# Four pieces in front instead of five: the load window of the last two tiles in a graph-convolution kernel

## Chip, cores and metric

The kernel runs on all 8 cores of one Trainium2 chip. Every core works on its own rows of the graph, and the time is the device time, in microseconds (us), of the slowest of the eight. The kernel before takes 224.44 us (median of two runs).

## What is computed

```python
# x (8192, 256) fp32, adj (8192, 8192) fp32 of zeros and ones, W (256, 256), b (256,)
h   = maximum(layernorm(x), 0)
A   = (adj != 0)
deg = sum(A, axis=0)                    # by column
out = x + (A @ (h @ W + b)) / deg[:, None]
```

Each core gives 1024 rows of the output. For these it needs the 1024 rows of `adj` (for `A @ h`) and the 1024 columns of `adj` (for `deg`), which overlap in one block. That is 1024 x 8192 values for the rows and 1024 x 7168 for the rest of the columns, in fp32, beside the whole of `x`.

## The kernel before

The kernel computes `z = A @ h` first, with TensorE, and multiplies by `W` afterwards. Its loads all go out on one queue, that of SyncE (SP in the profile), in an order that `load_order` writes down:

- first stage: `x` in pairs of batches, `adj` rows in 32 chunks of 1 MB (`row`), and every second batch one load of 1 MB of columns (`col`). VectorE (DVE) turns the rows into one-byte flags (`make_mask`), TensorE multiplies them.
- second stage: the rest of the 21 `col` loads. They hold the columns that belong to the first six of the core's eight output tiles. VectorE counts their nonzeros with an accumulating operation (`count`).
- third stage: the columns of tile 6 in seven pieces of 1024 columns, 512 KB each (`piece`, called P0 to P6 here), and the columns of tile 7 in nine pieces (`last`, called L0 to L8): five of 1024 columns, then 768, 512, 512 and 256. For P0 to P6 and L0 to L6 VectorE makes flags and ScalarE (ACT) sums them (`make_ring_flags`, `make_last_flags`, `sum_flags`); L7 and L8 are counted by VectorE alone. After L8 the last degree is reduced and inverted, tile 7 is finished (`finish`), and its output stored.

Rows, `col` loads and P0 to P6 go into a ring of seven slots (`adj_ring`), L0 to L8 into the memory of `h_parts`, which is free once TensorE is done. A landing is seen through a semaphore that reaches its value when the whole of a transfer has arrived.

How far the loads run ahead is set by waits in `sync_program`. In the first two stages a load waits until its slot is free (line 256). In the third stage there are other waits beside this one. The adj loads are numbered 0 to 59, and P0 is number 53:

- P0 to P3, which are below `WINDOW` in both kernels, wait for the landing of load 50, 50, 51 and 51 (line 260). In the kernel before P4 is below it too and waits for load 52, the last `col` load.
- the other pieces of tile 6 wait for the load that stands `WINDOW` in front of them (line 262).
- L0 to L8 wait for the piece that stands `WINDOW` in front of them, in the ring (line 273) or among themselves (line 275).

So in the kernel before a piece goes out when the fifth in front of it has landed: four are still on their way at that moment, and with the new one it is five. Behind L8 the same queue issues three stores: tiles 0 to 5, tile 6 and tile 7 (line 281), each after a wait for `finish` of its tiles (line 280).

Of the kernel before, what the change touches and what calls it, by code (L numbers as in the profile page):

```python
# [58 lines left out]
LAST_SUMMED = len(LAST_PARTS) - 2  # L59
SUMS = 1 + max(RING_PIECES, len(LAST_PARTS))  # L60
COL_GAP = 9 * R
WINDOW = 5

ROW_PITCH = P * ROW_GROUPS * R + 9 * R
PAIR = 2
# [47 lines left out]
def build_program():  # L113
# [21 lines left out]
    with ctx:  # L135
# [74 lines left out]
        def cols_from(load):  # L210
            start, length = col_starts[load], col_lengths[load]
            return cols[start:start + P * length].rearrange("(p w) -> p w", p=P)
# [16 lines left out]
        def adj_loaded(n):  # L229
            return s_adj[n % SLOTS], 16 * (n // SLOTS + 1)  # L230
# [12 lines left out]
        def sync_program(sp):  # L243

            n = 0
            for load in order:
# [10 lines left out]
                piece = n - (len(adj_order) - RING_PIECES)  # L257
                if 0 <= piece < WINDOW:

                    sp.wait_ge(*adj_loaded(n - piece - 3 + piece // 2))  # L260
                elif piece >= WINDOW:
                    sp.wait_ge(*adj_loaded(n - WINDOW))
                if load[0] == "row":
# [7 lines left out]
            for k, (first, length) in enumerate(zip(LAST_FIRST, LAST_PARTS)):  # L271
                if k < WINDOW:
                    sp.wait_ge(*adj_loaded(n - WINDOW + k))
                else:
                    sp.wait_ge(s_last[k - WINDOW], 16)
                sp.dma_start(last_in[:, first:first + length], cols_from(("last", k))).then_inc(s_last[k], 16)
# [352 lines left out]
```

## Time and profile before

| what | value |
|---|---|
| median of two runs | 224.44 us (224.11 to 224.77) |
| the profiled execution, whole | 225.28 us |
| its span on the slowest core, core 2 | 224.2 us |
| its spans on the eight cores | 221.3 to 224.2 us |
| data read by that core, and rate over the span | 71.57 MB, 324 GB/s |

The span is the time from a core's first to its last instruction. The profiled execution took 225.28 us, so 1.1 us lie outside the span of its slowest core; it is 0.84 us above the median. Times inside the profile are us from the span's start. A load's "time to landing" runs from its issue on the queue to the arrival of its last part. The "DMA share" is the mean busy share of the core's 16 DMA engines. "SPq" is the queue of SyncE, where a wait of a load shows.

### The profile page before, as it was taken

Reading aid. Unit: us, or ns where it says so; the run is one execution under the profiler, and the core shown is the slowest. Engines: PE = TensorE matmul, PEld = TensorE weight load, DVE = VectorE, ACT = ScalarE, POOL = GpSimd, SP = SyncE. Lnnn points to the kernel's source line nnn. Section 1 sums busy time; section 2 is a strip of 40 time slices with the busy share of each in tenths; the row PEclk is TensorE's granted clock in tenths of the full one; section 3 lists DMA queues with packets and bytes.
Section 4 is the critical chain, followed back from the end, with each engine's and each line's share of the span. In section 5 each row is a group of like instructions: output and inputs, shape, how many; then the busy total and the mean of one; then the engine's idle time right before and its main releaser. Section 6 shows DMA issues by size and latency. Waiting matters only on the chain.

```text
span 224.2 us, 2514 instructions; the slowest of 8 cores (221.3 to 224.2 us)
## 1 busy us (share of the span) xinstructions
PE 155.5 (69%) x688; PEld 72.5 (32%) x688; DVE 154.7 (69%) x336; ACT 81.1 (36%) x147; POOL 37.3 (17%) x23
## 2 busy tenths in 40 slices
PE   0007999999999899899898989999985960000000
PEld 0002444444444344344343434444434840000000
DVE  0366975794777679487658858995667785697554
ACT  0064752551455275052314505325013000008764
POOL 1003422113032130303303121251300000000000
PEclk9999999999999999999999999999997995555555
DMA  5999999999999999999999999999999999899995
GB/s 149 279 317 326 338 343 338 355 311 354 330 348 327 345 343 351 330 345 329 324 341 327 348 355 323 360 330 336 345 345 343 329 345 339 280 292 300 346 332 182
DMA packets 12319, 72.77 MB, mean 325 GB/s; under 512 B 1297, under 2 KB 2450, under 8 KB 4498
## 3 DMA queue, kind: packets, MB, share of 16 engines
q1 hardware_dynamic: 12160, 72.36, 96.3%
q10 hardware_dynamic: 146, 0.26, 0.4%
q8 instruction: 5, 0.08, 0.1%
q14 instruction: 8, 0.07, 0.1%
HBM read 71.57 MB, written 1.05 MB: 324 GB/s over the span
## 4 chain that ended last, share of the span: by engine, by line
DMA 83%; DVE 8%; issue 5%; ACT 3%; DVEq 0%; SPq 0%; ACTq 0%
DMA adj_ring<-rows 54%; DMA adj_ring<-cols 21%; DMA h_parts<-cols 4%; DMA x_own<-x 4%; DVE mask L417 2%; ACT own_flags L359 2%; DVE stats L384 1%; DVE flags L432 1%; DVE veps L394 1%; ACT L300 1%; DVE mv L391 0%; DVE mask L481 0%; DVE rstd L407 0%; DVE newt L405 0%; DVE newt L402 0%
## 5 line engine op out<-in xcount | busy, mean ns | idle before, releaser
L561 PE MATMUL ps_z<-mask,h_parts 128*128 128x512 fp8e5 x512 | 117.9, 384 | 2.8 <-POOL h_parts L292 2.7
L561 PEld LDWEIGHTS ps_z<-mask,h_parts 128*128 128x128 f16 x512 | 50.1, 99 | 66.9 <-issue 9.7
L417 DVE TENSOR_SCALAR mask<-adj_ring 128x2048 uint8<-128x2048 f32 x32 | 47.4, 1483 | 28.2 <-DMA adj_ring<-rows 28.2
L292 POOL TENSOR_TENSOR h_parts<-h_full,h_parts 128x1024 f16<-128x1024 f32 x16 | 36.6, 2285 | 120.9 <-ACT h_parts L321 120.9
L432 DVE TENSOR_SCALAR_CACHE_REDUCE flags<-adj_ring 128x2048 uint8<-128x2048 f32 (+1 forms) x24 | 48.2, 2019 | 12.1 <-DMA adj_ring<-cols 12.0
L550 PE MATMUL ps_count<-mask,ones 128*128 128x512 fp8e5 x128 | 33.7, 386 | 21.1 <-DVE mask L417 21.1
L310 ACT ACTIVATE h_full<-x_ring,shift,rstd 128x256 f32<-128x256 f32 x56 | 29.1, 589 | 41.5 <-DVE shift L410 41.5
L359 ACT ACTIVATE own_flags<-mask 128x1024 bf16<-128x1024 fp8e5 (+2 forms) x14 | 14.1, 1007 | 35.8 <-DVE mask L473 33.5
L550 PEld LDWEIGHTS ps_count<-mask,ones 128*128 128x128 f16 x128 | 12.2, 98 | 37.4 <-issue 24.0
L384 DVE BATCH_NORM_STATS2 stats<-x_ring 128x6 f32<-128x256 f32 x56 | 19.6, 413 | 0.0
L321 ACT ACTIVATE h_parts<-h_full 128x1024 f16<-128x1024 f32 x16 | 16.9, 1057 | 1.9
L300 ACT ACTIVATE root<-rvar 128x4 f32<-128x4 f32 x16 | 3.3, 205 | 34.0 <-DVE rvar L396 33.8
L384 DVE BATCH_NORM_STATS2 stats<-x_own 128x6 f32<-128x256 f32 x8 | 2.8, 413 | 9.3 <-DMA x_own<-x 9.3
L328 ACT ACTIVATE own_flags<-mask 128x1024 bf16<-128x1024 fp8e5 x8 | 8.3, 1042 | 0.0
L481 DVE TENSOR_SCALAR mask<-h_parts 128x1024 uint8<-128x1024 f32 (+2 forms) x7 | 4.5, 636 | 4.1 <-DMA h_parts<-cols 4.1
L394 DVE TENSOR_SCALAR veps<-mv 128x4 f32<-128x4 f32 x16 | 5.8, 364 | 1.7
L473 DVE TENSOR_SCALAR mask<-adj_ring 128x1024 uint8<-128x1024 f32 x7 | 4.9, 693 | 2.8 <-DMA adj_ring<-cols 2.8
L391 DVE BATCH_NORM_AGGREGATE mv<-stats 128x2 f32<-128x6 f32 x64 | 5.9, 155 | 0.1
L310 ACT ACTIVATE h_full<-x_own,shift,rstd 128x256 f32<-128x256 f32 x8 | 4.2, 590 | 4.0 <-DVE shift L410 4.0
L402 DVE SCALAR_TENSOR_TENSOR newt<-root 128x4 f32<-128x4 f32 x16 | 4.4, 274 | 1.7 <-ACT root L300 1.7
L300 ACT ACT_TABLE_LOAD x1 | 1.3, 1283 | 11.8 <-DVE rvar L396 11.8
L575 PE MATMUL ps_spare<-w_sb,x_ring 128*128 128x256 f32 x16 | 5.4, 474 | 0.0
(30 smaller groups left out, 46.8 us busy)
## 6 DMA issues: line engine op xcount, KB each, us to landing
adj_ring<-rows SPq DMA_DIRECT2D x32, 1024.0 KB, 24.2
adj_ring<-cols SPq DMA_DIRECT2D x21, 1024.0 KB, 19.5
x_ring<-x SPq DMA_DIRECT2D x7, 1024.0 KB, 26.1
adj_ring<-cols SPq DMA_DIRECT2D x7, 512.0 KB, 7.8
h_parts<-cols SPq DMA_DIRECT2D x5, 512.0 KB, 8.1
x_own<-x SPq DMA_DIRECT2D x1, 1024.0 KB, 8.1
out<-x_own SPq DMA_DIRECT2D x1, 768.0 KB, 4.5
h_parts<-cols SPq DMA_DIRECT2D x2, 256.0 KB, 5.5
```

The lines of the kernel that those rows point to most:

```text
L292: nc.gpsimd.tensor_tensor(h_lo[:, g:g + BATCH, :], h_full[:, batch % 2, :, :], h_hi[:, g:g + BATCH, :], ALU.subtract).then_inc(s_lo, 1)
L300: nc.scalar.activation(root[:, g:g + BATCH], rvar[:, g:g + BATCH], ACT.Sqrt).then_inc(s_root, 1)
L310: last = nc.scalar.activation(h_full[:, batch % 2, i, :], x_at(batch)[:, i, :], ACT.Relu, bias=shift[:, g:g + 1], scale=rstd[:, g:g + 1])
L321: nc.scalar.activation(h_hi[:, g:g + BATCH, :], h_full[:, batch % 2, :, :], ACT.Copy).then_inc(s_hi, 1)
L328: nc.scalar.activation(own_flags[:, 0, :], mask[:, t, :].bitcast(FP8), ACT.Copy, accum_out=deg_parts[:, t, 0:1]).then_inc(s_own, 1)
L359: nc.scalar.activation(own_flags[:, k % 2, 0:length], flags_at.bitcast(FP8), ACT.Copy, accum_out=deg_parts[:, t, 1 + part:2 + part]).then_ ...
L384: last = nc.vector.bn_stats(stats[:, batch % 2, i, :], x_at(batch)[:, i, :])
L394: ln_step(nc.vector.tensor_scalar(veps[:, g:g + BATCH], mv[:, g:g + BATCH, 1], LN_EPS, None, ALU.add))
L417: nc.vector.tensor_scalar(mask[:, g:g + ROW_GROUPS, :].rearrange("p g r -> p (g r)"), adj_ring[:, n % SLOTS, 0:ROW_GROUPS * R], 0.0, float ...
L432: last = nc.vector.tensor_scalar(flags[:, n % 2, at:at + length], adj_ring[:, k % SLOTS, at:at + length], 0.0, None, ALU.not_equal, ALU.ad ...
L550: nc.tensor.matmul(ps_count[ih][:, :], ones[:, :], moving(g, ih), start=(g == 0), stop=(g == GROUPS - 1))
L561: last = nc.tensor.matmul(ps_z[fh][ih][:, :], h_part[:, h_slot(g), fh * P:(fh + 1) * P], moving(g, ih), start=(g == 0 and h_part is h_hi), ...
```

## The change

The constant `WINDOW` goes from 5 to 4.

```diff
-WINDOW = 5
+WINDOW = 4
```

It is read in two loops of `sync_program`:

```python
piece = n - (len(adj_order) - RING_PIECES)
if 0 <= piece < WINDOW:
    sp.wait_ge(*adj_loaded(n - piece - 3 + piece // 2))
elif piece >= WINDOW:
    sp.wait_ge(*adj_loaded(n - WINDOW))
...
if k < WINDOW:
    sp.wait_ge(*adj_loaded(n - WINDOW + k))
else:
    sp.wait_ge(s_last[k - WINDOW], 16)
```

P0 to P3 keep their waits. P4 waits for P0 instead of load 52, P5 for P1, P6 for P2, L0 for P3, and so on to L4, which waits for L0 instead of P6, and L8, which waits for L4 instead of L3. Twelve loads thus wait for one landing more. No operation, no buffer and no byte is added or taken away.

## Rows read from the trace of the kernel before

**Rows 1.** Spans and granted clock of the slowest and the fastest core

```profile
core 2: 224.2 us, clock 0.905
core 7: 221.3 us, clock 0.899
```

**Rows 2.** Page: busy time by engine; GB/s in 40 slices of 5.6 us

```profile
PE 155.5 (69%) x688; PEld 72.5 (32%) x688; DVE 154.7 (69%) x336; ACT 81.1 (36%) x147; POOL 37.3 (17%) x23
GB/s 149 279 317 326 338 343 338 355 311 354 330 348 327 345 343 351 330 345 329 324 341 327 348 355 323 360 330 336 345 345 343 329 345 339 280 292 300 346 332 182
```

**Rows 3.** Chain that ended last: shares; pieces of its end (start, us, what)

```profile
DMA 83%; DVE 8%; issue 5%; ACT 3%; DVEq 0%; SPq 0%; ACTq 0%
...
198.67 7.64 DMA adj_ring<-cols
...
206.38 8.77 DMA h_parts<-cols
...
216.08 1.16 ACT own_flags L359 x2
```

**Rows 4.** Waits of SyncE's queue: us in total, times, longest

```profile
SPq L260 <- DMA adj_ring<-cols: 14.0, 3, 10.9
SPq L273 <- DMA adj_ring<-cols: 5.8, 5, 1.5
```

**Rows 5.** Core 2 by windows: engines, clock, DMA share and rate last

```profile
core 2: us, PE busy (x) PEld busy (x) DVE busy (x) ACT busy (x) POOL busy (x), PEclk, DMA share, GB/s
160.00:185.00 25.00, 19.46 (x82) 13.22 (x79) 19.11 (x20) 3.04 (x6) 0.00 (x0) 0.93 1.00 339
...
192.00:196.00 4.00, 0.00 (x0) 0.00 (x0) 2.45 (x4) 0.00 (x0) 0.00 (x0) 0.50 0.82 259
...
202.00:216.00 14.00, 0.00 (x0) 0.00 (x0) 8.58 (x18) 9.99 (x18) 0.00 (x0) 0.50 1.00 335
216.00:220.00 4.00, 0.00 (x0) 0.00 (x0) 2.60 (x6) 3.73 (x7) 0.00 (x0) 0.50 0.91 317
```

**Rows 6.** VectorE's timeline: operations that waited for a landing (start, us, operation, idle before)

```profile
189.79 1.22 DVE L432 TENSOR_SCALAR_CACHE_REDUCE flags<-adj_ring 128x1024 uint8<-128x1024 f32 x1 [1.57 <-DMA adj_ring<-cols]
...
193.47 2.29 DVE L432 TENSOR_SCALAR_CACHE_REDUCE flags<-adj_ring 128x2048 uint8<-128x2048 f32 x1 [1.31 <-DMA adj_ring<-cols]
...
196.29 2.29 DVE L432 TENSOR_SCALAR_CACHE_REDUCE flags<-adj_ring 128x2048 uint8<-128x2048 f32 x1 [0.52 <-DMA adj_ring<-cols]
...
198.78 2.29 DVE L432 TENSOR_SCALAR_CACHE_REDUCE flags<-adj_ring 128x2048 uint8<-128x2048 f32 x1 [0.20 <-DMA adj_ring<-cols]
...
217.73 0.69 DVE L481 TENSOR_SCALAR mask<-h_parts 128x1024 uint8<-128x1024 f32 x1 [0.17 <-DMA h_parts<-cols]
```

**Rows 7.** Timeline of SyncE's queue: P4, P5, L8, first and last store

```profile
198.67 0.33 SPq L266 DMA_DIRECT2D adj_ring<-cols  x1
...
199.97 0.33 SPq L266 DMA_DIRECT2D adj_ring<-cols  x1
...
216.44 0.33 SPq L276 DMA_DIRECT2D h_parts<-cols  x1
...
216.86 0.40 SPq L281 DMA_DIRECT2D out<-x_own  x1
...
222.49 0.33 SPq L281 DMA_DIRECT2D out<-x_own  x1
```

**Rows 8.** DMA issues: count, KB each, us to landing; then tile 7's store

```profile
adj_ring<-rows SPq DMA_DIRECT2D x32, 1024.0 KB, 24.2
adj_ring<-cols SPq DMA_DIRECT2D x7, 512.0 KB, 7.8
out<-x_own SPq DMA_DIRECT2D x1, 768.0 KB, 4.5
...
h_parts<-cols SPq DMA_DIRECT2D x1, 128.0 KB, 3.9
...
DMA to landing us min/median/max: 1.7/1.7/1.7
```

## The prediction

> **What bounds the kernel now.** I read the spans first: the slowest core takes 224.2 us and the fastest 221.3 us [rows 1], so nothing here is far from the others, and core 2 sets the time. Then the busy times and the data rate: no compute engine is busy for more than 69% of the span, while the rate stands at 311 to 360 GB/s from the third slice to the last but one, but for a dip to 280, 292 and 300 GB/s in slices 35 to 37 (190.6 to 207.4 us) [rows 2]. The chain of waits says the same in another way: 83% of the span is DMA, and DVE has 8% and ACT 3% [rows 3]. The kernel is bound by the stream of its loads. What the change can do must therefore come through that stream, or through what follows its last landing.
>
> The change acts from 198.7 us on. There the chain consists of landings that release issues: a piece issued at 198.67 us lands 7.64 us later, this releases the issue of one at 206.38 us, which lands after 8.77 us, and only then, from 216.08 us, do ACT's sums take over for the end [rows 3]. The queue of SyncE shows it too: line 260 waits 14.0 us in three waits, line 273 waits 5.8 us in five [rows 4]. That the chain goes through the waits doesn't yet mean that they cost anything. A wait on a landing delays the stream only if the engines have nothing left to do meanwhile, and this is what the DMA share tells: from 202 to 216 us, with five pieces in flight, it is 1.00 at 335 GB/s. With the deep queue of 1 MB loads before, from 160 to 185 us, it was 1.00 at 339 GB/s [rows 5]. So the window of five costs at most 4 GB/s in 339, about 1%, or 0.2 us of these 14 us.
>
> **What the change does to the issues.** It removes no operation and adds none: 12 loads, P4 to P6 and L0 to L8, are issued one landing later. The landing of P0 releases P5 at 199.97 us and that of L3 releases L8 at 216.44 us [rows 7]. Between these two lie ten landings, so one comes every 16.47 / 10 = 1.65 us. P4, now issued at 198.67 us, will go out at about 199.97 us (1.3 us later), each of the full pieces about 1.65 us later than now, and L8 when L4 has landed, at about 217.7 us (DVE's flags of L4 start at 217.73 us after a wait on it [rows 6]), 1.3 us later. What is late next is a load's own arrival, and I take it in three places.
>
> **Full pieces.** At an issue, four pieces are unlanded now and three after. A piece issued fourth in line is due 4 x 1.65 = 6.6 us after its issue. Does it need less than that? The upper bound is what a piece takes now, 7.8 us [rows 8]; the lower bound is a transfer with nothing in front, 1.7 us for the 128 KB store of tile 7 [rows 8]. The nearest evidence is how the time goes with the amount in flight. Seven loads of 1 MB (7.3 MB) took 24.2 us, 3.3 us for each MB; five pieces (2.6 MB) take 7.8 us, 3.0 us for each MB [rows 8]. The time falls in proportion, with no fixed part left over; four pieces, 2.1 MB, should then take 2.1 x 3.0 = 6.3 us, less than the 6.6 us that are there. I take 0 us for the full pieces. If a piece kept its 7.8 us, a landing would come every 7.8 / 4 = 1.95 us, 0.30 us more than now, and 12 of them would cost 3.6 us; that is the upper end.
>
> **The last piece.** L8 is issued at 216.44 us and lands 3.9 us later, at 220.3 us [rows 7, 8]. After the change it goes out at 217.7 us, so 2.6 us are left for it if the end isn't to move. By the store's 1.7 us it has them, by its present 3.9 us it would be 1.3 us late. But the 3.9 us are spent behind L4 to L7, of which L4 will have landed, and the store stands nearer to a load with little in front. L5 to L7 hold 0.39 + 0.26 + 0.26 MB, 0.92 MB together, which is 2.7 us at 339 GB/s [rows 5], and L8 stands behind them in either kernel. I take 0 us, with 0 to 1.3 us as the bounds.
>
> The Trainium skill has a price for this in DMA: Bandwidth & Descriptors, section "Anatomy of one DMA — SWDGE (gpsimd) path": about 2.0 us fixed, most of it the receipt of the last write, and the bytes over 436 GB/s. For L8 that would be an estimate of 2.3 us against the 2.6 us that are left, and for a full piece 3.2 us against 6.6 us; the sum by it would be 0 us as well, though with only 0.3 us to spare for L8. It is written for another issuing path than the one used here, and no row shows a load with nothing in front of it.
>
> **What stands behind L8 on the queue.** The three stores. The first goes out at 216.86 us, right behind L8, and takes 4.5 us [rows 7, 8]; it will go out at about 218.1 us and land by 222.6 us if all of its shift is passed on. The store of tile 7 is issued at 222.49 us and takes 1.7 us, which ends the span at 224.2 us [rows 7, 8]. The first store's cover is thus the tail of degree arithmetic; without it the last store would queue behind it for 0.1 us. Since the first store now waits behind the loads anyway, I take 0 us, bounds 0 and 0.2 us. ScalarE's sums of the last flags start from the landing of L2, at 216.08 us [rows 3]; they follow the landings, which I don't move.
>
> **What could be gained.** A load has landed when the slowest of its parts has, and the rows show that the parts are uneven. Load 50 landed just before 193.47 us, and loads 51 and 52, 2.1 MB or 6.2 us of work at 339 GB/s, were not yet landed. Yet the DMA share from 192 to 196 us is 0.82 at 259 GB/s [rows 5, 6]: some of the 16 DMA engines had already run dry while the slowest held the landing back. While they were idle, the landings sped up: a megabyte every 3.68 us before (189.79 to 193.47 us), then 2.82 and 2.49 us [rows 6], where the even rate is 1.05 MB / 339 GB/s = 3.1 us. So holding the fast ones back let the slow one catch up by (3.1 - 2.82) + (3.1 - 2.49) = 0.9 us. A narrower window could do a little more of that, and 0.9 us is its upper end. From 216 to 220 us the share is 0.91 [rows 5], so the engines do finish unevenly at the end and something is there to be had, 0.09 x 4 = 0.36 us if it were all evened out. Against this, with a share of 1.00 in the window before [rows 5], the fast engines hardly reach the end of their work now, and one piece less will hold them back only now and then. I take 0 us, with -0.9 us as the bound.
>
> The Trainium skill states the first half of this in DMA: Bandwidth & Descriptors, section "Why a DMA increments its semaphore by 16 and not by 1": the engines that share a DMA finish independently, and only the full count means that all has landed. It speaks against this change as much as for it: three pieces ahead of the slowest engine are fewer than three ahead of the fastest, and by this rule alone the fast engines would run dry, which is the second rival.
>
> **The sum.** Profiled execution: 225.28 us + 0 (full pieces) + 0 (last piece) + 0 (stores) - 0 (evening out) = 225.28 us, no change. The profiled execution lies 0.84 us above the median of 224.44 us, and I carry the difference of zero over to it: 224.4 us. Two percent, which is about what a measurement of this kernel can tell from no change, would be 4.5 us.
>
> **Rivals.** (1) *The fast engines are held back and the slowest catches up.* For it speak the 0.9 us above and the 0.91 share at the end; against it that the share is 1.00 with five pieces. It gives 223.5 us. (2) *The window is too small for the slowest landing, and the stream runs dry*, slower than before. Place: every issue from P4 to L4. It decides once a piece with three in front takes over 6.6 us to land. Price: 3.6 us by the unchanged 7.8 us; or, if the 20 us from 200 to 220 us went at the share of 0.82 that was seen with two 1 MB loads in flight, 20 / 0.82 - 20 = 4.4 us. It gives 228.0 to 228.8 us. For it speaks that 2.1 MB in flight did leave engines idle at 192 to 196 us; against it that this came after a deep queue in which the parts had drifted apart, and that the slow part, which sets the end, was sped up by it. (3) *Only the last piece is exposed.* It decides at 2.6 us from issue to landing of L8, and gives up to 1.3 us: 225.7 us at the most, 225.1 us for half of it.
>
> **How the numbers follow.** No change (223.9 to 224.9 us) 0.60; rival 1 (223.3 to 223.9 us) 0.17; rival 3 (224.9 to 225.8 us) 0.16; rival 2 (225.8 to 229 us) 0.07. Slices 35 to 37 [rows 2] show that core 2 owes part of its time to a dip before the change acts, which can fall out otherwise in another execution; that is inside the first range. The range of 223.3 to 225.8 us leaves out rival 2 and the fringe of rival 1, about 0.1. Only the upper end of rival 2 is slower by over 2% (228.9 us): 0.02. For faster by over 2% nothing in the rows has the size: 0.01. Within 2%: 0.97.
>
> **What the profile of the changed kernel would show.** The issue of P4 right after P0's landing, and L8's after L4's. The time to landing of the 512 KB pieces at about 6.3 us instead of 7.8 us: then they are limited by what is queued in front. A DMA share of 0.97 or more from 202 to 216 us; under 0.95 at an unchanged pace of landings would speak for rival 1, and with landings every 1.8 us or more for rival 2. L8's landing at 2.6 us or less after L4's, else rival 3. I would be wrong if the time to landing stays near 7.8 us, or if the end comes from the stores, with tile 7's store taking clearly more than 1.7 us.

## The result and the profile after

The changed kernel takes 225.01 us (median of 21 runs, 224.54 to 225.95) against 224.30 us for the kernel before (20 runs, 223.47 to 224.82): a ratio of 1.0037, 95% interval 1.0025 to 1.0048. It is slower by 0.7 us between the medians and by 0.8 us by the ratio, which is taken over all the executions. The time lies inside the stated range, but the forecast was no change, and the interval excludes that. It also lies in the band of the prediction's third rival (224.9 to 225.8 us), which the first experiment rules out, so that it fell inside the range is luck.

The page of the changed kernel, of core 0, its slowest, gives the spans, the busy times and the rate in 40 slices:

```profile
span 224.9 us, 2514 instructions; the slowest of 8 cores (221.6 to 224.9 us)
...
PE 154.7 (69%) x688; PEld 72.2 (32%) x688; DVE 153.1 (68%) x336; ACT 80.9 (36%) x147; POOL 36.1 (16%) x23
...
GB/s 148 280 335 312 345 335 351 339 322 347 341 341 339 334 344 342 334 335 338 335 342 326 342 334 347 334 338 334 351 337 342 345 334 337 209 344 257 350 318 224
...
DMA 80%; issue 8%; DVE 7%; ACT 1%; SPq 1%; DVEq 0%; ACTq 0%
```

The busy times are those of [rows 2]. The slowest core again owes part of its time to a dip before the change acts: slice 35 (191 to 197 us) has 209 GB/s here, as core 2 had 280 and 292 in slices 35 and 36 in [rows 2]. The other seven cores stand at 321 to 352 GB/s from 191 to 197 us, and core 0 at 205, so the dip comes and goes from core to core; it lies before P4's issue at 200.82 us and isn't the change's. The waits of SyncE's queue, in us in total, times and longest, show that the issues were moved as meant: line 260 has two waits instead of three, and line 262 has three.

```profile
SPq L260 <- DMA adj_ring<-cols: 12.6, 2, 11.0
SPq L273 <- DMA adj_ring<-cols: 6.1, 4, 2.2
SPq L275 <- DMA h_parts<-cols: 5.4, 5, 1.9
SPq L262 <- DMA adj_ring<-cols: 4.5, 3, 2.9
```

Against [rows 4], line 273 keeps about the same total (6.1 us for 5.8 us). The landing of P0 releases P4 on this core at 200.82 us; the timeline of the queue shows P4 to P6 and the last store:

```profile
200.82 0.33 SPq L266 DMA_DIRECT2D adj_ring<-cols  x1
202.09 0.33 SPq L266 DMA_DIRECT2D adj_ring<-cols  x1
203.34 0.33 SPq L266 DMA_DIRECT2D adj_ring<-cols  x1
...
223.17 0.33 SPq L281 DMA_DIRECT2D out<-x_own  x1
```

The DMA issues by line, with their median time to landing, answer to [rows 8]. Before, on core 2, the full pieces of tile 7 took 8.1 us:

```profile
h_parts<-cols SPq DMA_DIRECT2D x5, 512.0 KB, 8.1
```

After, on core 0, they take 6.0 us, and L8 takes 2.5 us instead of 3.9 us:

```profile
adj_ring<-cols SPq DMA_DIRECT2D x7, 512.0 KB, 6.9
h_parts<-cols SPq DMA_DIRECT2D x5, 512.0 KB, 6.0
...
out<-x_own SPq DMA_DIRECT2D x1, 768.0 KB, 4.2
h_parts<-cols SPq DMA_DIRECT2D x2, 256.0 KB, 4.3
...
h_parts<-cols SPq DMA_DIRECT2D x1, 128.0 KB, 2.5
```

The loss shows in the stream, and one core doesn't tell it. The windows of the changed kernel from 202 to 216 us, of core 0, core 3 and core 6 out of the eight (share and rate last), are these:

```profile
202.00:216.00 14.00, 0.00 (x0) 0.00 (x0) 9.23 (x20) 10.26 (x19) 0.00 (x0) 0.50 0.98 309
...
202.00:216.00 14.00, 0.00 (x0) 0.00 (x0) 8.42 (x18) 9.85 (x18) 0.00 (x0) 0.50 0.98 320
...
202.00:216.00 14.00, 0.00 (x0) 0.00 (x0) 7.96 (x16) 9.39 (x17) 0.00 (x0) 0.50 0.89 269
```

The mean of the eight cores is a share of 0.97 at 306 GB/s; the same mean for the kernel before is 0.99 at 330 GB/s, and core 2 alone, on which the prediction stood, showed 1.00 at 335 [rows 5]. At a full rate of 339 GB/s the missing 24 GB/s over 14 us are 1.0 us of stream. The landings say the same more mildly: from P3's to L4's one comes every 1.65 us in the mean of the eight cores, 1.58 us before, which makes 0.5 us over eight landings, and L8 has landed at 219.0 us in the mean instead of 218.4 us. These are single executions, one of each kernel, and core 6 with its 269 GB/s weighs heavily; the experiments show how far such figures scatter.

### The profile page after: what moved, and what is told of

Its sections match the earlier page's. It is cut to its first block, busy times and chain, and to the rows that moved or that the text cites. A ratio compares the mean times of both kernels' runs of the same rounds, so it can differ in the third digit from the quotient of the medians.

```text
span 224.9 us, 2514 instructions; the slowest of 8 cores (221.6 to 224.9 us)
## 1 busy us (share of the span) xinstructions
PE 154.7 (69%) x688; PEld 72.2 (32%) x688; DVE 153.1 (68%) x336; ACT 80.9 (36%) x147; POOL 36.1 (16%) x23
## 4 chain that ended last, share of the span: by engine, by line
DMA 80%; issue 8%; DVE 7%; ACT 1%; SPq 1%; DVEq 0%; ACTq 0%
DMA adj_ring<-rows 53%; DMA adj_ring<-cols 24%; DMA h_parts<-cols 3%; DVE mask L417 2%; DVE flags L432 2%; ACT own_flags L359 1%; SPq L264 1%; DVE veps L394 1%; DVE stats L384 1%; SPq L252 0%; DVE mask L481 0%; DVE rstd L407 0%; DVE newt L405 0%; DVE newt L402 0%; DVE x_own L462 0%
## 5 line engine op out<-in xcount | busy, mean ns | idle before, releaser
L561 PE MATMUL ps_z<-mask,h_parts 128*128 128x512 fp8e5 x512 | 119.5, 388 | 1.2 <-POOL h_parts L292 1.0
L561 PEld LDWEIGHTS ps_z<-mask,h_parts 128*128 128x128 f16 x512 | 50.8, 100 | 65.7 <-issue 8.3
L417 DVE TENSOR_SCALAR mask<-adj_ring 128x2048 uint8<-128x2048 f32 x32 | 49.3, 1541 | 28.5 <-DMA adj_ring<-rows 28.4
L292 POOL TENSOR_TENSOR h_parts<-h_full,h_parts 128x1024 f16<-128x1024 f32 x16 | 35.3, 2207 | 121.5 <-ACT h_parts L321 121.5
L394 DVE TENSOR_SCALAR veps<-mv 128x4 f32<-128x4 f32 x16 | 4.2, 260 | 1.7
L346 ACT ACTIVATE x_ring<-ps_count 128x512 f32<-128x512 f32 x2 | 1.2, 608 | 11.2 <-PE ps_z L561 11.2
L573 PE MATMUL ps_spare<-b_pad,x_ring 128*128 128x256 f32 x8 | 2.5, 389 | 3.3 <-ACT x_ring L349 3.3
```

The costliest lines, as they stand in the source:

```text
L292: nc.gpsimd.tensor_tensor(h_lo[:, g:g + BATCH, :], h_full[:, batch % 2, :, :], h_hi[:, g:g + BATCH, :], ALU.subtract).then_inc(s_lo, 1)
L394: ln_step(nc.vector.tensor_scalar(veps[:, g:g + BATCH], mv[:, g:g + BATCH, 1], LN_EPS, None, ALU.add))
L417: nc.vector.tensor_scalar(mask[:, g:g + ROW_GROUPS, :].rearrange("p g r -> p (g r)"), adj_ring[:, n % SLOTS, 0:ROW_GROUPS * R], 0.0, float ...
L561: last = nc.tensor.matmul(ps_z[fh][ih][:, :], h_part[:, h_slot(g), fh * P:(fh + 1) * P], moving(g, ih), start=(g == 0 and h_part is h_hi), ...
```

## The experiments

Each kernel is the one before with a list in place of the constant, which says for each of P0 to P6 and L0 to L8 how many pieces in front of it must have landed. The kernel before is `[0] * 4 + [5] * 12`, the change `[0] * 4 + [4] * 12` (P0 to P3 keep their own waits). Loads, buffers and arithmetic stay the same, but for the split of the pieces in the two kernels that say so. The ratios are to the kernel before on the same chip. Beside them I give in places the mean span of the eight cores over all executions of a kernel, which a dip on one core hardly moves, with 1.96 standard errors of the difference. Rates, shares and times to landing are from one profiled execution of each kernel.

```diff
-WINDOW = 5
+AHEAD = [0] * 4 + [5] * 12
...
-                elif piece >= WINDOW:
-                    sp.wait_ge(*adj_loaded(n - WINDOW))
+                elif piece >= 4:
+                    sp.wait_ge(*adj_loaded(n - AHEAD[piece]))
...
+                ahead = AHEAD[RING_PIECES + k]
```

My theory after the result was that full pieces come too late for the stream (theory B, the prediction's second rival at a smaller price); its rival was that only the last, small loads are exposed (theory A, the prediction's third).

**The tail alone.**

```diff
-AHEAD = [0] * 4 + [5] * 12
+AHEAD = [0] * 4 + [5] * 8 + [4] * 4
```

> Only L5 to L8 wait for the fourth piece in front; P4 to L4 keep the fifth. Theory A (the last, small pieces are exposed: L8 goes out 1.3 us later and has only the 2.6 us after L4's landing): slower by nearly all of the change's 0.8 us, ratio 1.003 to 1.004, L8 landing later than the other loads' pace gives. Theory B (each full piece comes too late for the faster DMA engines, which lose work there): ratio 0.999 to 1.001.

Measured: 223.31 us against 223.53 us before, ratio 0.9994 (0.9982 to 1.0006), and a mean span of the cores that is the same within 0.1 us. The issues of L5 to L8 can come later at no cost that can be measured. L8's time to landing is 3.1 us in the mean of the eight cores (2.5 to 3.6), 4.0 us in the kernel before: it had been queueing, and stopped. On the slowest core:

```profile
h_parts<-cols SPq DMA_DIRECT2D x1, 128.0 KB, 3.2
```

Theory A falls. From 202 to 216 us the mean of the cores is a share of 0.97 at 323 GB/s, though nothing was lost.

**The full pieces alone.**

```diff
-AHEAD = [0] * 4 + [5] * 12
+AHEAD = [0] * 4 + [4] * 8 + [5] * 4
```

> Only P4 to L4 wait for the fourth piece in front; L5 to L8 keep the fifth. Theory A (exposed last pieces): ratio 0.999 to 1.001. Theory B (full pieces too late): ratio 1.003 to 1.004, with a DMA share visibly under 1.00 between 200 and 216 us.

Measured: 223.95 us against 223.53 us, ratio 1.0029 (1.0010 to 1.0048), 0.65 us of 223.5 us with an interval from 0.2 to 1.1 us. The mean span of the cores grows by 0.42 us (0.27 to 0.57), so all cores lose, not the slowest alone. The full pieces of tile 7 on the slowest core:

```profile
h_parts<-cols SPq DMA_DIRECT2D x5, 512.0 KB, 6.1
```

The rate from 202 to 216 us is 317 GB/s in the mean of the cores, but the share is 0.99, not visibly lower; that part of the expectation missed. The profiled execution (223.56 us) was the second shortest of the twelve, and its landings came every 1.57 us, so it can't show where in the stream the loss arises. Set beside the tail alone (0.97 and 323 GB/s, and no loss), share and rate of a single execution don't tell four from five. The times do: the loss is at the full pieces, as theory B has it, and about the size of the whole change's.

**One piece fewer still.**

```diff
-AHEAD = [0] * 4 + [5] * 12
+AHEAD = [0] * 4 + [3] * 12
```

> P4 to L8 wait for the third piece in front, so two are unlanded at an issue. Theory A: L8 has about 1.9 us after L5's landing and lands about 1 us later than with four; 226 to 226.5 us, ratio 1.007 to 1.010, the full pieces still every 1.65 us. Theory B: a full piece needs more than three landings' 4.9 us, so landings come every 1.8 to 2.0 us; 228 to 230 us, ratio 1.015 to 1.025.

Measured: 227.38 us, ratio 1.0170 (1.0148 to 1.0191). The ratio lies in theory B's range (the time just under its 228 us) and far over theory A's. Its window from 202 to 216 us on its slowest core, core 3, which is also the one with the lowest rate (276 GB/s in the mean):

```profile
202.00:216.00 14.00, 0.00 (x0) 0.00 (x0) 7.11 (x15) 7.99 (x14) 0.00 (x0) 0.50 0.87 240
```

**One piece more.**

```diff
-AHEAD = [0] * 4 + [5] * 12
+AHEAD = [0] * 4 + [6] * 12
```

> P4 to L8 wait for the sixth piece in front. Theories A and B: nothing is exposed or idle with five already, ratio 0.998 to 1.001. Theory C (the parts drift apart with a wide window, and the landings wait for the slowest): slower, ratio 1.002 or more, which would mean that five lies between two losses.

Measured: 223.94 us, ratio 1.0017 (1.0005 to 1.0029). Slightly slower, as theory C would have it, though it shows the loss and not the cause. By the mean span of the cores it is 0.50 us (0.34 to 0.66), as much as the full pieces alone lose with four.

**Where among the full pieces.** Two kernels divide the full pieces between the entry to the window and the rest.

```diff
-AHEAD = [0] * 4 + [5] * 12
+AHEAD = [0] * 4 + [4] * 3 + [5] * 9
```

> P4 to P6 alone wait for the fourth piece in front; L0 to L8 keep the fifth. If the loss sits at the entry to the window, where P4 no longer goes out at load 52's landing: ratio 1.002 to 1.003, like P4 to L4 together. If it is the same at every piece, 3 of 8: about 1.001.

```diff
-AHEAD = [0] * 4 + [5] * 12
+AHEAD = [0] * 4 + [5] * 3 + [4] * 5 + [5] * 4
```

> L0 to L4 alone wait for the fourth piece in front; P4 to P6 and L5 to L8 keep the fifth. Loss at the entry: 0.999 to 1.0005. Loss at every piece, 5 of 8: about 1.002.

Measured: 1.0017 (0.9996 to 1.0039) for P4 to P6, 1.0013 (0.9993 to 1.0033) for L0 to L4. Together they make the 1.0029 of both, and neither side has all of it by its middle value, but each interval includes no change as well as the whole. The mean span of the cores settles a part of it: it grows by 0.35 us (0.15 to 0.55) for P4 to P6 and by 0.36 us (0.12 to 0.60) for L0 to L4, so both places lose something. How the loss is divided between them stays open.

**The entry earlier.**

```diff
-sp.wait_ge(*adj_loaded(n - piece - 3 + piece // 2))
+sp.wait_ge(*adj_loaded(n - piece - 4 + piece // 2))
```

> Window of five as before, but P0 to P3 go out one landing of a 1 MB load earlier (at loads 49, 49, 50 and 50). If engines that run dry at 192 to 196 us cost time: 0.5 to 1 us faster, ratio 0.996 to 0.998, with the DMA share there back at 0.97 or more. If the rest there is what lets the slowest engine catch up: ratio 1.000 or above.

Measured: 1.0005 (0.9989 to 1.0022). This chip's runs were longer in general (227.05 us for the kernel before), so the entry falls at 195 to 199 us. There the mean share of the cores is 0.985 at 337 GB/s, against 0.96 at 325 to 327 GB/s in the two kernels above, which are the same up to P3. The engines were fuller and the time stayed. Engines that run dry there are not a loss that could be had back so; the expected gain of 0.5 to 1 us missed.

**Two in flight, and one.**

```diff
-AHEAD = [0] * 4 + [5] * 12
+AHEAD = [0] * 4 + [2] * 12
```

> P4 to L8 wait for the second piece in front, so a new piece has one in front. By the prediction's proportional time (3.0 us for each MB in flight) a piece needs 3.1 us for its landing and nothing is lost. By a fixed part in each landing (three in flight showed 5.4 us, four about 6.2 us): 4.5 to 5 us for a piece, a landing every 2.3 to 2.5 us, 233 to 236 us.

```diff
-AHEAD = [0] * 4 + [5] * 12
+AHEAD = [0] * 4 + [1] * 12
```

> P4 to L8 each go out when the piece in front has landed, so each travels alone on its core. It measures the response of a 512 KB load with nothing in front. By the proportional time: 1.6 us, no loss. With a fixed part: 3.5 to 4.2 us, a landing in each such time, 250 to 257 us.

Measured, one execution each: 237.66 us with two (227.05 us before on that chip) and 251.24 us with one (223.93 us before). Both are on the side of a fixed part. The times to landing (4.7 and 3.65 us in the mean of the cores) are as expected of it; the whole time with one is too, and with two it is 1.7 us over the expected range, on a chip that was 3 us slower in general. The row of the full pieces of tile 7 in the DMA issues (KB each, median us to landing), on the slowest core of each kernel, with one in flight:

```profile
h_parts<-cols SPq DMA_DIRECT2D x5, 512.0 KB, 4.0
```

with two:

```profile
h_parts<-cols SPq DMA_DIRECT2D x5, 512.0 KB, 4.7
```

and with six:

```profile
h_parts<-cols SPq DMA_DIRECT2D x5, 512.0 KB, 9.4
```

The same row on all eight cores, in the mean, makes the curve that the prediction lacked. The second row for four is the kernel with the full pieces alone; its tail waits for five. The second row for five is that with the tail alone. Each row is one execution, and not all are of the same chip; with two the stage lies some 3 us later, so that the same 14 us cover an earlier part of it.

| in flight after an issue | us to landing, L0 to L4 | divided by the number in flight | DMA share, 202 to 216 us | GB/s | ratio |
|---|---|---|---|---|---|
| 9 | 11.5 | (1.28) | 1.00 | 332 | 1.0016 |
| 6 | 9.2 | 1.54 | 1.00 | 337 | 1.0017 |
| 5 (before) | 7.8 | 1.56 | 0.99 | 330 | 1 |
| 5, tail 4 | 7.7 | 1.53 | 0.97 | 323 | 0.9994 |
| 4 (changed) | 6.8 | 1.70 | 0.97 | 306 | 1.0037 |
| 4, P4 to L4 | 6.3 | 1.57 | 0.99 | 317 | 1.0029 |
| 3 | 5.6 | 1.86 | 0.90 | 276 | 1.0170 |
| 2 | 4.7 | 2.34 | 0.69 | 210 | |
| 1 | 3.65 | 3.65 | 0.44 | 136 | |

The third column is the interval between two landings once the window is what sets it. Measured from P3's landing to L4's it is 3.67 us with one in flight, 2.39 with two, 1.91 with three, 1.65 and 1.57 with four, and 1.54 to 1.58 from five on. So from five on it is the stream's own pace, about 1.56 us, and from three down it grows; with four the two executions disagree. With nine the ring and what came before bound the loads, and the number in flight is not nine for all of them. In the changed kernel's 6.8 us, two cores stand at 8.0 us and the other six at 6.0 to 6.9 us.

**Amount or grain.** What counts in four pieces, their 2.1 MB or that a refill comes only once in 1.6 us? To tell these apart I went to where the loss is large, so the answer is for that amount and is only carried over to four: three in flight, in L0 to L8 alone, with full pieces and with halves.

```diff
-AHEAD = [0] * 4 + [5] * 12
+AHEAD = [0] * 4 + [5] * 3 + [3] * 9
```

> P4 to P6 keep the fifth piece in front, L0 to L8 wait for the third. The same loss at every landing as with three for all of P4 to L8 (1.0170 there, 12 loads): 9 of 12 of it, ratio 1.011 to 1.014.

```diff
-LAST_PARTS = [R] * 5 + [768, 512, 512, 256]
+LAST_PARTS = [512] * 10 + [768, 512, 512, 256]
...
-AHEAD = [0] * 4 + [5] * 12
+AHEAD = [0] * 4 + [5] * 3 + [3, 4, 4, 5, 5, 6, 6, 6, 6, 6, 5, 4, 3, 3]
```

> As e11_last3, but the five full pieces of tile 7 are ten of 512 columns, issued so that the same amount is in flight after each issue (1.57 MB). If the amount in flight against the response of a landing sets the loss: ratio 1.010 to 1.014, like e11_last3, with a time to landing of about 5 us for 256 KB loads. If the grain of the issues sets it (each issue brings half as much, twice as often): less than half of e11_last3's loss, ratio 1.002 to 1.006.

```diff
-AHEAD = [0] * 4 + [5] * 12
+AHEAD = [0] * 4 + [5] * 3 + [5, 6, 6, 7, 7, 8, 8, 9, 9, 10, 9, 8, 7, 6]
```

> The ten half pieces with the amount in flight of the kernel before (2.62 MB): the control. If half pieces cost nothing by themselves: 0.999 to 1.002. If the end is set by ScalarE's sums, which take 0.72 us for 512 columns against 1.25 us for 1024: up to 1.003.

Measured: 1.0143 (1.0114 to 1.0172) with full pieces, just over the upper edge of what was expected, 1.0136 (1.0115 to 1.0157) with halves at the same amount in flight, and 1.0010 (0.9996 to 1.0025) for halves at the amount of the kernel before. Halves cost next to nothing in themselves (0.22 us by the mean span, 0.06 to 0.38), and they take nothing off the loss: with 1.57 MB it is the amount in flight. In the DMA issues the 256 KB loads take 4.5 us on the slowest core of the halves at three (5.0 us in the mean of the cores):

```profile
h_parts<-cols SPq DMA_DIRECT2D x12, 256.0 KB, 4.5
```

and 6.8 us (7.2 us in the mean) on that of the control:

```profile
h_parts<-cols SPq DMA_DIRECT2D x12, 256.0 KB, 6.8
```

**A much wider window.**

```diff
-AHEAD = [0] * 4 + [5] * 12
+AHEAD = [0] * 4 + [9] * 12
```

> P4 to L8 wait for the ninth piece in front (the ring's slots still bound P4 to P6). If a wider window lets the parts of a landing drift apart and the kernel then ends later: more of what six showed, ratio 1.003 to 1.006. If six against five was next to nothing: ratio 1.000 to 1.002, because the engines are busy in either.

Measured: 1.0016 (1.0000 to 1.0031). It doesn't grow from six to nine. So there is a small loss of 0.4 us in a window wider than five, by six's interval a real one, and by the mean span of the cores too (0.50 us with six, 0.35 us with nine, 0.20 to 0.50), but I can't say from where. None of the kernels is faster than the one before, and five is the best of the widths tried; with the tail at four it is as good.

## Why the prediction was wrong

**What bounds the kernel.** Right: the changed kernel is bound by the same stream, with the same busy times, and its landings come later while its engines have no more to do. That two percent is about what can be told from no change was wrong: the interval is 0.12% wide to either side.

**Full pieces, taken as 0 us: this step failed.** It cost 0.65 us (ratio 1.0029, 0.2 to 1.1 us) where only the full pieces wait for the fourth. Two numbers in the step were bad.

- The time to landing was taken to fall in proportion to the amount in flight, "with no fixed part left over", from 24.2 us for 7.3 MB and 7.8 us for 2.6 MB [rows 8]. In both of these the engines were busy all the time [rows 5], and then the time to landing is the amount in flight over the rate, whatever a single load would take: 2.6 MB at 335 GB/s are 7.8 us, and with six in flight 3.15 MB at 337 GB/s are 9.3 us, for 9.2 us measured. (The 7.3 MB alone would take 21.5 us at 339 GB/s; they leave out the loads of `x` that stand between the rows on the same queue.) Two such points say nothing about a fixed part. The runs with few in flight show it: 3.65 us for a load alone, 4.7 us with one in front, 5.6 us with two, thus about 2.7 us and 0.9 to 1.0 us for each piece. Carried on, which is an estimate, that is 6.5 to 6.6 us with four and 7.4 to 7.6 us with five.
- The time there is was taken as 6.6 us, four landings at the 1.65 us of core 2. That core was the slowest, and its landings came slowest too; in the mean of the cores the stream gives one every 1.56 us, and the prediction's own 339 GB/s makes 1.55 us of 0.52 MB. That is 6.2 us for four and 7.8 us for five. By the curve the time that a piece needs is just covered with five; with four it lacks 0.3 to 0.4 us in every four landings, 0.08 to 0.1 us each, and over the eight loads P4 to L4 0.6 to 0.8 us.

This estimate agrees with the 0.65 us measured, but it isn't shown by a trace at four. The kernel with the full pieces alone had 6.3 us there, which by the same sum would lose 0.2 us, and the changed kernel 6.8 us, which would lose 1.2 us. That the loss is at the full pieces is shown, and so is a stream that runs short with three, two and one; that the same shortage makes the 0.65 us at four is argued from them.

So the second rival, to which I gave 0.07 and 3.6 to 4.4 us, was the mechanism as far as the runs tell, at a fifth of its price. Its point of decision was stated as a piece that takes over 6.6 us with three in front; it lies at 6.2 us. Its price rested on a piece that keeps its whole 7.8 us, which is a queue's length and shrinks with the queue. Its other price, 4.4 us, rested on a share of 0.82 with "two 1 MB loads in flight", and that was misread: P0 and P1 went out at 193.36 and 194.11 us, at the landing of load 50, so from 194.11 us on four loads and 3.1 MB were out. The sign that I named for it, landings every 1.8 us or more, was that of a large loss; three in flight shows it (1.86 us by the time to landing, 1.91 us by the landings), four doesn't.

**The last piece, 0 us with up to 1.3 us.** Right in the value: the tail alone gave 0.9994. L8's 3.9 us had indeed been spent in the queue, and became 2.5 us on core 0 and about 3 us in the mean. The bound of 2.6 us was bad: L8 lands 3.0 us after L4 in the mean of the cores (2.6 to 3.6), which by the sign named would speak for the third rival. But it does so 3.2 us after with the tail alone, where nothing is lost, and 3.2 us after with the full pieces alone, where the tail still waits for the fifth. The Trainium skill's price (DMA: Bandwidth & Descriptors, section "Anatomy of one DMA — SWDGE (gpsimd) path") would have given 2.3 us for L8 and 3.2 us for a full piece alone; the runs show 2.4 us for L8 on the slowest core with one in flight, and 3.65 us for a full piece. So for a full piece alone it is 0.45 us short, and the measurement decides. Set against four landings it left 3 us to spare; what each piece in front adds, 0.9 to 1.0 us, comes on top.

**The stores, 0 us.** Nothing speaks against it: the last store takes from 223.17 to 224.9 us, 1.7 us as in [rows 8], and the first 4.2 us. The tail alone, which moves them as much as the change does, cost nothing.

**Evening out, 0 us with up to 0.9 us.** No gain showed in any run. The kernel with an earlier entry, which removes a part of the dry spell from which I had read the 0.9 us, neither gained nor lost (1.0005), so the spell may be neutral; that the slowest part catches up in it was read from one core's landings and isn't shown by a run. The Trainium skill's rule that the parts of a load finish independently (DMA: Bandwidth & Descriptors, section "Why a DMA increments its semaphore by 16 and not by 1") pointed the right way as to the sign: if a window is counted in landings, it is narrower for the faster engines than its number says. No run shows the single engines, and the mean share of 0.97, against 0.99 before, is no evidence, since the tail alone has 0.97 too and loses nothing.

**What stays open.** How the loss is divided over P4 to L4 (the two parts measured 1.0017 and 1.0013, each with an interval that reaches from none of the loss to all of it), whether engines that run dry early make it at four, and why six and nine are slower by 0.4 us. That five is the best width is thus measured, but only its narrow side has an explanation.

## What to carry to other kernels

A time to landing that is read in a busy stream is a queue's length. It can't tell how few loads in flight will do. Before a window is narrowed, look for the time of a load with little in front of it, add what each further load costs, and compare it with that many landings at the stream's even pace over all cores, not at the pace of the one slowest core; if the two are within some per cent, expect a small loss. What counts is the amount in flight: with 1.57 MB out, pieces of 512 KB and of 256 KB lost the same (1.0143 and 1.0136). And a loss of some tenths of a us is read from many executions, on all cores, not from the share of one trace.

## What the runs showed of the hardware

- A 512 KB load alone on its core's queue, with the eight cores all loading in this way, takes 3.65 us to land (3.3 to 4.0 us by core), and each further one in flight adds 0.9 to 1.0 us up to three. At the stream's full pace a piece takes 1.56 us. So pieces in flight overlap to a large part. With 1.6 MB in flight (three pieces) the rate is 276 GB/s, with 2.1 MB 306 and 317, with 2.6 MB 330 and 323, and with 3.1 MB 337.
- With two in flight the DMA share was still 0.69 and with three 0.90. The share falls more slowly than the rate (276 of 330 GB/s with three is 0.84), and a share of 0.97 to 0.99 says nothing of a loss of this size: the full pieces alone had 0.99 and lost 0.65 us, the tail alone had 0.97 and lost nothing.
